# Output projection in three rounded terms, with the rounding on ScalarE and the rests on GpSimd

## The diff under test

The weights and the outputs are each split into a part rounded to the type float32r and a rest. The product is hi x hi, hi x lo and lo x hi, 24 matmuls a half in place of 16 records of float32. ScalarE rounds the outputs (`oT_hi`) behind the squares of the half before, GpSimd subtracts (`oT_lo`) behind the inverse root of the half before, and TensorE runs the 16 matmuls with `oT_hi` and then the 8 with `oT_lo`. ScalarE's exponentials now stand ahead of the layer's input. VectorE makes the weights' two parts once.

```diff
--- before.py
+++ after.py
@@ -1306,7 +1306,8 @@
 
     wo_raw, gw_raw, ln2, ident, heads, oin, rd, x1 = ahead.wo_raw, ahead.gw_raw, ahead.ln2, ahead.ident, ahead.heads, ahead.oin, ahead.rd, ahead.x1
     mhalf = sb("mhalf", [P, T])
-    woT, gwT = sb("woT", [P, 2, D]), sb("gwT", [P, 2, NE])
+    woT, gwT = [sb(f"woT{part}", [P, 2, D], f32r) for part in range(2)], sb("gwT", [P, 2, NE])
+    oT_hi, oT_lo = sb("oT_hi", [P, 2, HT], f32r), sb("oT_lo", [P, 2, HT], f32r)
     sums = sb("sums", [P, 2, 64])
     sums_part = [sb(f"sums_part{k}", [P, 2, 64], f32r) for k in range(2)]
     oT, xgT = [sb(f"oT{r}", [P, 2, HT]) for r in range(2)], sb("xgT", [P, 2, HT])
@@ -1328,7 +1329,7 @@
     p1, p2, p3 = (ctx.enter_context(nc.psum_tensor(f"c_p{i}", [P, 2, 512], f32)) for i in (1, 2, 3))
     p4 = ctx.enter_context(nc.psum_tensor("c_p4", [P, T, NE], f32))
     p5 = ctx.enter_context(nc.psum_tensor("c_p5", [P, NE, C], f32))
              "r_done", "xg_done", "base_done", "st0", "st1", "xg_st1", "xg_st2", "xgT_ps", "xgT_done", "lg_ps", "lg_done", "top_done", "tidx_done",
              "diff_done", "ed_done", "den_done", "rec_done", "share_done")
     s = {n: stage_semaphore(nc, ctx, "c_" + n) for n in names}
@@ -1387,11 +1388,20 @@
         g.memset(within[:, :, 0], 0.0)
         g.affine_select(out=lower[:], in_=lower[:], compare_op=ALU.is_gt, fill=0.0, base=0, pattern=[[1, P]], channel_multiplier=-1).then_inc(s["lower_done"], 1)
 
+        def output_low(n, half):
+
+            pool.wait_ge(s["oT_hi"], n + 1)
+            g.tensor_tensor(oT_lo[:], oT[half][:], oT_hi[:].bitcast(f32), ALU.subtract).then_inc(s["oT_lo"], 1)
+
+        output_low(0, 0)
+
         def body(n, half, b, b_next, before, after):
             pool.wait_ge(s["ms_done"], n * T + (T + 1))
             g.tensor_scalar(r_s[:], ms[:], EPS, None, ALU.add).then_inc(s["ms_eps"], 1)
             pool.wait_ge(s["ms_eps"], n + 1)
             g.tensor_tensor(r_s[:], r_s[:], mhalf[:], ALU.pow).then_inc(s["r_done"], 1)
+            if after:
+                output_low(n + 1, 1 - half)
         halves(pool, body)
 
     @block.scalar
@@ -1423,6 +1433,14 @@
                 i = nc.scalar.activation(y[:, t], x1[half][:, t], ACT.Identity, scale=norm[:, n * T + t, 0:1], bias=norm[:, n * T + t, 1:2])
             i.then_inc(s["y_done"], 1)
 
+        def output_high(n, half):
+
+            act.wait_ge(s["oT_done"], n + 1)
+            if n > 0:
+                act.wait_ge(s["h_ps"], n)
+            nc.scalar.copy(oT_hi[:], oT[half][:]).then_inc(s["oT_hi"], 1)
+
+        output_high(0, 0)
         layer_input(0, 0, 0)
         act.wait_ge(s["sums_done"], 1)
         for k in range(2):
@@ -1440,9 +1458,11 @@
                 act.wait_ge(s["ms_done"], n * T + (t + 1))
                 nc.scalar.activation(sq[:], h[:, t], ACT.Square, scale=D ** -0.5, accum_out=ms[:, t:t + 1]).then_inc(s["ms_done"], 1)
             if after:
-                layer_input(n + 1, 1 - half, b_next)
+                output_high(n + 1, 1 - half)
             if before:
                 exponentials(n - 1)
+            if after:
+                layer_input(n + 1, 1 - half, b_next)
         halves(act, body)
         router_input(N - 1)
         store_base(N - 1, 1)
@@ -1465,13 +1485,15 @@
                 dve.wait_ge(s[f"oin{half}"], b * 32)
             dve.wait_ge(s["rd_ps"], n + 1)
             if n > 1:
-                dve.wait_ge(s["h_ps"], n - 1)
+                dve.wait_ge(s["oT_lo"], n - 1)
             V_.tensor_tensor(oT[half][:], oin[half][:], p1[:], ALU.mult).then_inc(s["oT_done"], 1)
 
         V_.memset(whole[:], 1.0)
         normalised(0, 0, 0, False)
         dve.wait_ge(s["wT_ps"], 1)
-        V_.tensor_copy(woT[:].rearrange("p k m -> p (k m)"), p2[:, 0])
+        V_.tensor_copy(woT[0][:].rearrange("p k m -> p (k m)"), p2[:, 0]).then_inc(s["wT_hi"], 1)
+        dve.wait_ge(s["wT_hi"], 1)
+        V_.tensor_tensor(woT[1][:].rearrange("p k m -> p (k m)"), p2[:, 0], woT[0][:].bitcast(f32).rearrange("p k m -> p (k m)"), ALU.subtract)
         V_.tensor_copy(gwT[:].rearrange("p k m -> p (k m)"), p2[:, 1, 0:2 * NE]).then_inc(s["wT_done"], 1)
         dve.wait_ge(s["sums_in"], 32)
         V_.reciprocal(sums[:], sums[:]).then_inc(s["sums_rec"], 1)
@@ -1622,12 +1644,19 @@
 
         def body(n, half, b, b_next, before, after):
             n1 = n + 1
-            pe.wait_ge(s["oT_done"], n1)
+            def term(t, o, w, k, first, final):
+                return mm(p2[:, t // 2, (t % 2) * D:(t % 2 + 1) * D], o[:, k, t * P:(t + 1) * P], w[:, k, :], start=(first and t % 2 == 0), stop=final, skip_group_check=True)
+
+            pe.wait_ge(s["oT_hi"], n1)
             for t in range(T):
                 if before and t % 2 == 0:
                     pe.wait_ge(s["h_done"], 2 * n - 1 + t // 2)
+                for w, k in ((0, 0), (1, 0), (0, 1), (1, 1)):
+                    term(t, oT_hi, woT[w], k, w == 0 and k == 0, False)
+            pe.wait_ge(s["oT_lo"], n1)
+            for t in range(T):
                 for k in range(2):
-                    i = mm(p2[:, t // 2, (t % 2) * D:(t % 2 + 1) * D], oT[half][:, k, t * P:(t + 1) * P], woT[:, k, :], start=(k == 0), stop=(k == 1))
+                    i = term(t, oT_lo, woT[0], k, False, k == 1)
             i.then_inc(s["h_ps"], 1)
             if before:
                 router_transposes(n - 1, 1 - half)
```

More of the change, by code:

```diff
@@ L1330, in output_projection_and_gate @@
     p5 = ctx.enter_context(nc.psum_tensor("c_p5", [P, NE, C], f32))
-    names = ("lower_done", "iota_done", "start_done", "raw_in", "chosen_done", "hot_done", "cum_done", "slot_ps", "where_done", "slot_done", "wT_ps", "wT_done", "in0", "in1", "sums_in", "sums_rec", "sums_hi", "sums_done", "sums_out", "rd_ps",  "oin0", "oin1", "rd0", "rd1", "in_free", "oT_done", "h_ps", "h_done", "y_done", "ms_done", "ms_eps",
+    names = ("lower_done", "iota_done", "start_done", "raw_in", "chosen_done", "hot_done", "cum_done", "slot_ps", "where_done", "slot_done", "wT_ps", "wT_hi", "wT_done", "oT_hi", "oT_lo", "in0", "in1", "sums_in", "sums_rec", "sums_hi", "sums_done", "sums_out", "rd_ps",  "oin0", "oin1", "rd0", "rd1", "in_free", "oT_done", "h_ps", "h_done", "y_done", "ms_done", "ms_eps",
              "r_done", "xg_done", "base_done", "st0", "st1", "xg_st1", "xg_st2", "xgT_ps", "xgT_done", "lg_ps", "lg_done", "top_done", "tidx_done",
```

## What the kernel has to compute

```python
def _attention(x, wq, wk, wv, wo, num_heads=16):
    ...
    out = jnp.einsum('bhqk,bkhd->bqhd', probs, v).reshape(B, S, H)
    return out @ wo.T
...
h = x + _attention(_rmsnorm(x, ln1_w), wq, wk, wv, wo)
h = h + _moe(_rmsnorm(h, ln2_w), gate_w, w1, w2, w3)
...
logits = xf @ gate_w.T
rw, sel = jax.lax.top_k(logits, TOP_K)
```

## Baseline

| what | before |
|---|---|
| median of three runs | 2899.1 us |
| profiled execution: its time, its span | 2888.95 us, 2887.2 us |
| TensorE, VectorE, ScalarE, GpSimd busy, share of the whole span | 97%, 80%, 63%, 24% |
| the changed stage, 1940 to 2084 us: TensorE, VectorE, ScalarE, GpSimd busy | 133.3, 120.4, 83.4, 19.8 us |
| granted TensorE clock in that stretch | 0.87 of full speed |
| the projection's matmuls in it (L1630) | 256 records, 76.1 us |
| the 32 additions of `h` (L1552): first and last start | 1949.2 and 2080.1 us |
| their wait for the projection (L1630) | 5.6 us in 3 waits |
| VectorE's wait for the exponential (L1529 for L1416) | 3.9 us in 7 waits |

### Its profile

One profiled execution on the slowest core, in us unless ns is written; L12 is line 12 of the kernel. 1 busy time (PEld: TensorE's weight loads), 2 busy tenths in 40 slices (PEclk: granted clock), 3 DMA queues, 4 the chain that ended last, 5 costly groups with the idle time before them and its releaser, 6 DMA issues. The chain is left out here.

```text
span 2887.2 us, 66483 instructions
## 1 busy us (share of the span) xinstructions
PE 2788.4 (97%) x24301; PEld 1808.5 (63%) x24302; DVE 2314.4 (80%) x4224; ACT 1810.8 (63%) x3609; POOL 696.3 (24%) x996
## 2 busy tenths in 40 slices
PE   7999999989999999999999999999888999999997
PEld 5777777754444444444444444447776888888886
DVE  7777778769999999999999999968796656656564
ACT  4666666637888888888888888875543222222221
POOL 3322333220000000000000000001104665666564
PEclk8999999989999999999999999998889999999999
DMA  2333333332222222222222222217742333333332
GB/s 63 115 106 110 116 113 118 127 130 71 84 71 79 76 64 71 72 62 76 68 67 74 60 77 68 67 48 224 234 161 38 53 53 53 51 53 52 52 54 39
DMA packets 170759, 243.27 MB, mean 84 GB/s; under 512 B 30920, under 2 KB 118240, under 8 KB 170512
## 3 DMA queue, kind: packets, MB, share of 16 engines
q1 hardware_dynamic: 121920, 170.57, 19.3%
q0 software_dynamic: 31152, 52.33, 9.2%
q10 hardware_dynamic: 17440, 16.98, 2.0%
HBM read 126.53 MB, written 111.21 MB: 82 GB/s over the span
## 5 line engine op out<-in xcount | busy, mean ns | idle before, releaser
L1079 ACT ACTIVATE b_probs<-b_p_e 128x512 f32<-128x512 f32 x2048 | 1088.3, 599 | 168.3 <-PE b_p_e L1224 131.4
L1146 DVE TENSOR_REDUCE b_mxq<-b_p_m 128x1 f32<-128x1024 f32 x512 | 601.9, 1220 | 44.4 <-PE b_p_m L1173 36.7
L1146 DVE TENSOR_REDUCE mxq<-b_p_m 128x1 f32<-128x1024 f32 x496 | 583.1, 1220 | 37.0 <-PE b_p_m L1173 30.1
L1224 PE MATMUL b_p_e<-qst,kst 64*128 64x512 f32 x1024 | 371.8, 445 | 1.1
L1224 PE MATMUL b_p_e<-b_qst,b_kst 64*128 64x512 f32 x1024 | 370.6, 444 | 1.0
L1173 PE MATMUL b_p_m<-b_kst,b_qst 64*128 64x512 f32 x1024 | 364.3, 440 | 0.0
L1173 PE MATMUL b_p_m<-kst,qst 64*128 64x512 f32 x992 | 355.9, 445 | 1.6 <-DVE b_mxq L1146 1.6
L1197 PE MATMUL b_p_o<-b_probs,b_vst 128*32 128x128 f32 (+2 forms) x4616 | 315.6, 366 | 0.4 <-ACT b_probs L1079 0.4
L1197 PE MATMUL b_p_o<-b_probs,vst 128*32 128x128 f32 (+2 forms) x4608 | 314.3, 365 | 0.0
L2086 DVE TENSOR_SCALAR raw<-d_p_y,raw 128x256 f32<-128x256 f32 x136 | 65.9, 484 | 256.3 <-issue 140.3
L2012 ACT COPY raw<-d_p_h 128x128 f32<-128x128 f32 x136 | 36.4, 268 | 365.6 <-PE d_p_h L2146 346.7
(11 more groups left out here) (342 smaller groups left out, 5209.2 us busy)
## 6 DMA issues: line engine op xcount, KB each, us to landing
qk_d<-a_hi SPq DMA_DIRECT2D x32, 512.0 KB, 2.8
qk_d<-a_lo SPq DMA_DIRECT2D x32, 512.0 KB, 3.8
v_d<-v_s SPq DMA_DIRECT2D x16, 1024.0 KB, 4.6
qst<-qk_d SPq DMA_DIRECT2D x192, 64.0 KB, 2.7
kst<-qk_d SPq DMA_DIRECT2D x192, 64.0 KB, 2.6
b_qst<-qk_d SPq DMA_DIRECT2D x192, 64.0 KB
b_kst<-qk_d SPq DMA_DIRECT2D x192, 64.0 KB
raw<-in_L_ffn_w_dram SPq DMA_DIRECT2D x24, 512.0 KB, 4.8
```

What stands on the lines that cost most here:

```text
L1079: nc.scalar.activation(probs[(2 * step + e % 4 // 2) % BUFS][:, (e % 2) * 512:(e % 2 + 1) * 512], p_e[(slot(e) if more1 else e) % EB][:], ...
L1146: V_.reduce_max(mxq[half][:, h, qt:qt + 1], p_m[j % 2][:], AX.X).then_inc(s["m_red"], 1)
L1224: mm(p_e[u % EB][:], kst[r][rows(h), kt * P:(kt + 1) * P], qst[r][rows(h), a * 512:(a + 1) * 512], start=True, stop=True).then_inc(s["e_ps ...
```

## A guess before measuring

A new loop through GpSimd's subtraction was to bound each half at 9.5 us against 8.7: 0.8 us in some 15 halves, 12 us, less about 2.5 on the first projection. Forecast 2908 us, range 2900 to 2917.

## Timing with the edit

The kernel now needs 0.79% more time.

The changed kernel takes 2921.57 us (median of four runs, 2913.19 to 2925.96) against 2898.42 us of the kernel before in the same comparison: ratio 1.0079, 95% interval 1.0067 to 1.0090. It is slower by 0.8%, or 23 us.

What follows compares the result with a forecast made beforehand.

Steps and rivals of the forecast that it cites:

- That VectorE needs 8.1 us a half of its own: Projection stage: VectorE's own work takes 8.1 us a half, the floor once the new loop is shorter.
- The loop of 9.5 us: Projection stage: addition, squares 2.22 us later, power's end at 5.82, subtraction 2.5, eight products 1.1; next addition after 9.5 us.
- The copy on ScalarE hides beside the power: Projection stage: ScalarE's added copy of 1,024 columns runs while GpSimd computes the power, adding nothing to the half.
- 2.5 us back on the first projection: First projection, at a low clock and ahead of everything: the change gives about 2.5 us back.
- The way to a faster kernel: Subtraction takes 1.6 us or less, loop falls under 8.1, earlier exponentials end a 0.5 us wait: 2891 us; faster: 0.08.

## Review

### Why the prediction was wrong

The forecast was 2908 us, between 2900 and 2917. Measured were 2921.6 us against 2898.4. Slower was right, but the loss of 23 us was about two and a half times the 9 us that the forecast was above the time before. Two steps failed, the length of VectorE's own work and the length of the loop, and the cost that each left out is enough for the loss.

**The main cause.** The change puts ScalarE's rounding behind the squares and GpSimd's subtraction behind the inverse root. The halves of the stage grow from 8.7 to 10.25 us, and two limits lie at that length. First, while GpSimd subtracts two SBUF tiles for 2.4 us, one of VectorE's small instructions (the scan of the counts, a cast of eight columns, an addition to four columns) stands still until GpSimd is done. Second, the 24 products (16 with the rounded outputs, then 8 with the rests) can't start before the rounding, and they end so late that the next addition would wait for them. Each is enough alone. The kernel before with nothing but an idle GpSimd subtraction added took 2921.2 us against 2893.95. The changed kernel without any subtraction, with powers of about the same time in its place (it leaves the rests out of the result), took 2923.5 us against 2893.95. With both moved ahead (rounding ahead of the squares, subtraction ahead of the root), same work and same output, the kernel took 2896.8 us against 2897.4.

**That VectorE needs 8.1 us a half of its own** was the first step that failed. It was about so in the kernel before, where several halves take 8.3 us. In the changed kernel its three small groups at the end of the counting were busy 37.9 us in place of 9.2, 2.05 us more in each of 14 halves. The prediction knew of the two-input operation on GpSimd only its length. The profile before had the sign: VectorE's row scaling in the first stage, `a_xn`, is one form with a median of 409 ns and a maximum of 1430. From that line's view and from the timeline of the first stage:

```profile
L371 DVE TENSOR_SCALAR a_xn<-a_xin,a_mv,a_rstd x64: 400/409/1430, 9.0 to 540.6; 128x256 f32<-128x256 f32 x64
```

```profile
23.95 3.36 DVE L371 TENSOR_SCALAR a_xn<-a_xin,a_mv,a_rstd 128x256 f32<-128x256 f32 x4
24.25 1.30 POOL L618 TENSOR_TENSOR a_kh<-a_k_s,a_e_tail 128x512 f32<-128x512 f32 x1 [4.54 <-ACT a_e_tail L269]
25.52 1.32 POOL L636 TENSOR_TENSOR a_qh<-a_q_s,a_e_cum 128x512 f32<-128x512 f32 x1
```

Four of these take 3.36 us beside two GpSimd products, and 1.38 us where they lie nearly alone. The prediction took the GpSimd product's length from this very place and did not look at who stood beside it.

The Trainium skill, page "SBUF — State Buffer", section "Who interferes with whom", states that VectorE and GpSimd share one pair of SBUF ports as an exclusive lock: a VectorE instruction with two SBUF inputs contends with a GpSimd instruction that reads SBUF, a copy, cast or tensor-scalar can when its operands meet certain conditions, and a reduction never does on this chip. Beside the subtraction the traces agree: the scan (2.47 us for 0.31), the cast (about 2.2 for 0.17) and `den` (2.36 for 0.17) stood, the reduction (0.29) did not. Beside the powers they do not: within one of 1.43 us, which also reads two SBUF tiles, VectorE's product of two SBUF inputs took its usual 0.17 us.

**The loop of 9.5 us** (addition, squares, root, subtraction, last eight products) was the second step that failed. In one half of the changed kernel (the addition at 2023.45) the length was met, 9.55 us from the addition to the projection's end, but there its terms erred both ways: the root ended 5.3 us after the addition and not 5.8, and the last eight products took 1.83 us and not 1.1. With GpSimd's subtraction replaced by powers, so that nothing on VectorE stands, the halves take 10.0 and 10.5 us by turns, and the last eight products 2.05 and 1.71 us. They were priced from rows of a stage in which products start 0.12 us apart, but in this stage the granted clock is 0.75 of 2.4 GHz on the mean.

**"The copy on ScalarE hides beside the power"** was half right. It takes 1.03 us and ends before the power does, but the 16 products that wait for it were not in the sum. They took 3.1 us in that same half and up to 3.78 in others. With the rests made on VectorE and ready in time, 24 products behind the rounding took 5.3 us in one half, and a half was still 10.2 us on the mean. The sum followed the slowest operand and forgot the queue behind the earlier one.

**2.5 us back on the first projection.** From VectorE's first instruction to the first addition it was 9.2 us and became 8.5: 0.7 back. The projection there, of the kernel before and then of the changed one:

```profile
1942.94 6.26 PE L1630 MATMUL c_p<-c_woT,c_oT 128*128 128x256 f32 x16
```

```profile
1955.72 2.38 POOL L1394 TENSOR_TENSOR c_oT_lo<-c_oT,c_oT_hi 128x1024 fp32r<-128x1024 f32 x1 [2.32 <-ACT c_oT_hi L1441]
...
1956.02 3.78 PE L1648 MATMUL c_p<-c_woT,c_oT_hi 128*128 128x256 f32 x16 [0.19 <-DVE c_gwT L1497]
...
1959.60 1.68 PE L1648 MATMUL c_p<-c_woT,c_oT_lo 128*128 128x256 f32 x8
```

The products take 5.3 us in place of 6.3, as they start some 0.22 us apart here and not 0.12, and they begin 0.3 us later, behind the weights' two parts on VectorE. The rests are ready at 1958.10, before TensorE asks for them.

The sum as measured: 15 x 1.56 = 23.4 us, less 0.7, is 22.7, against 23.2 between the medians.

**The way to a faster kernel** did not add up. With a subtraction of 1.6 us the loop's other terms give 5.8 + 1.6 + 1.1 = 8.5 us, which is over the 8.1 us that it was to fall under. The subtraction took 2.4 us.

### What to carry to other kernels

Before work goes to GpSimd beside a full VectorE, look at which VectorE instructions will lie beside it: a two-input subtraction of 2.4 us held VectorE up by 2.05 us a half beside a scan, a cast or a tensor-scalar, and mostly by 0.3 where maxima, a reduction and a product from PSUM lay beside it. Where a product is split by operand, follow each operand's own chain to the end, with every product that queues behind it. And when undoing one cost changes nothing, look for a second one of the same length before giving up the first: here either cost alone held the halves at 10.2 to 10.3 us, and only with both gone did the whole loss of 23 us come back.

### What was not expected of the hardware

- GpSimd's busy time is not what holds VectorE up. Powers of six and four columns, 1.4 and 1.0 us long, let a VectorE cast that started within one of them pass in 0.18 us; a subtraction of 1,024 columns, 2.4 us long, held it to its end.
- The granted clock of TensorE in the stage fell from 0.88 (stretch from 1960 to 2080 us) to 0.75 with the change, where TensorE waits 24.4 us for the rounding, and stands at 0.84 and 0.87 with rounding and subtraction, or powers, ahead. That the waits lower it was not isolated. How much of the chain's length is the clock's stays open: 16 products took 2.13 us in a half of the kernel with rounding and subtraction ahead and 3.78 in a half of the one with the subtraction on VectorE. With only the idle subtraction added to the kernel before, the granted clock of the stretch was 0.82.
- A kernel in which TensorE alone is freed from GpSimd, with the subtraction running on, has no measurement: as it was written, ScalarE could overwrite the rounded outputs while GpSimd still read them. Nor were the two moves, rounding ahead and subtraction ahead, measured one at a time with the subtraction on GpSimd, so the share of each in the 23 us stays open.
